# Wide attention of a two-layer decoder: the products with the values moved ahead of the next queries

**Trace summary.** How to read it: one execution, slowest core, us unless ns; L and a number is a source line. 1 busy time by engine, 2 the same in 40 slices (tenths; PEclk the granted TensorE clock), 3 DMA queues, 4 the chain that set the end, 5 groups by cost and what they waited for, 6 DMA issues and landing times.

```text
span 197.9 us, 4272 instructions; the slowest of 8 cores (195.5 to 197.9 us)
## 1 busy us (share of the span) xinstructions
PE 176.8 (89%) x1653; PEld 120.5 (61%) x1653; DVE 138.5 (70%) x352; ACT 89.6 (45%) x183; POOL 83.2 (42%) x113
## 2 busy tenths in 40 slices
PE   6997879788989789999986769999999999999991
PEld 5576656445645569558864324544465669889991
DVE  7666656478878765977678849888898585626163
ACT  3075964515503732927344687677665600010000
POOL 8846626899212010000025279767878731000002
PEclk9999999999999966999999999999999999999999
DMA  5899996000000000000000000000000000000000
GB/s 96 224 226 298 372 315 244 11 0 3 3 0 0 0 2 3 0 0 3 3 3 0 0 0 0 3 0 2 2 3 0 0 3 0 0 3 0 0 0 27
DMA packets 2037, 9.15 MB, mean 46 GB/s; under 512 B 353, under 2 KB 866, under 8 KB 1762
## 3 DMA queue, kind: packets, MB, share of 16 engines
q1 hardware_dynamic: 2018, 8.89, 15.4%
HBM read 8.76 MB, written 0.13 MB: 45 GB/s over the span
## 4 chain that ended last, share of the span: by engine, by line
PE 70%; DVE 13%; ACT 7%; issue 3%; DMA 3%; POOL 2%; SPq 1%; POOLq 0%; DVEq 0%
PE PS L1028 7%; PE PS L912 7%; PE PS L902 4%; PE PS L505 3%; PE PS L465 3%; PE PS L903 3%; DMA R<-in_rows 3%; PE PS L609 3%; PE PS L1045 3%; PE PS L928 2%; PE PS L420 2%; DVE NMP L1586 2%; PE PS L514 2%; PE PS L409 2%; PE PS L436 2%
## 5 line engine op out<-in xcount | busy, mean ns | idle before, releaser
L1354 POOL TENSOR_TENSOR SM<-SM,powm 128x1 f32<-128x1 f32 (+2 forms) x12 | 7.3, 611 | 49.3 <-DVE SM L1527 49.3
L1996 DVE TENSOR_REDUCE NMW<-PS 128x1 f16<-128x512 f32 x32 | 20.7, 687 | 6.3 <-PE PS L884 5.7
L1293 ACT ACTIVATE AREA<-PS,LN_LIFT 128x512 f32<-128x512 f32 x32 | 20.3, 685 | 6.7 <-PE PS L903 3.7
L1494 POOL TENSOR_TENSOR VP<-VP,AREA 128x512 f32<-128x512 f32 x16 | 20.3, 1271 | 6.0 <-ACT AREA L1293 5.2
L1073 ACT ACTIVATE AREA<-PS,LN_LIFT 128x512 f32<-128x512 f32 (+1 forms) x24 | 14.6, 633 | 18.1 <-PE PS L469 10.9
L1586 DVE TENSOR_REDUCE NMP<-PS 128x4 f16<-128x512 f32 (+2 forms) x24 | 14.4, 625 | 4.7 <-PE PS L437 4.6
L912 PE MATMUL PS<-AREA,VX 128*64 128x256 f32 x128 | 15.5, 384 | 0.0
L1353 POOL TENSOR_TENSOR SM<-SM,powm 128x1 f32<-128x1 f32 x2 | 1.1, 548 | 32.8 <-DVE SM L1527 32.8
L2009 DVE RECIPROCAL V<-PS 128x256 f32<-128x256 f32 x8 | 14.1, 1758 | 1.1 <-PE PS L921 0.8
L1028 PE MATMUL PS<-AREA,W 128*128 128x256 f32 x64 | 14.3, 379 | 0.0
L902 PE MATMUL PS<-AREA,KHL 128*128 128x512 f16 x32 | 12.3, 385 | 2.1 <-ACT AREA L1286 2.1
(11 more groups left out here) (320 smaller groups left out, 423.0 us busy)
## 6 DMA issues: line engine op xcount, KB each, us to landing
W<-in_w SPq DMA_DIRECT2D x1, 3460.0 KB, 29.5
W<-in_w SPq DMA_DIRECT2D x1, 1888.0 KB, 18.4
AREA<-in_convrows SPq DMA_DIRECT2D x1, 768.0 KB, 12.8
AREA<-in_w SPq DMA_DIRECT2D x1, 512.0 KB, 8.3
R<-in_rows SPq DMA_DIRECT2D x1, 512.0 KB, 10.0
W<-in_w SPq DMA_DIRECT2D x1, 416.0 KB, 13.6
W<-in_w SPq DMA_DIRECT2D x1, 259.0 KB, 6.6
W<-in_w SPq DMA_DIRECT2D x1, 256.0 KB, 2.8
```

The costliest lines, as they stand in the source:

```text
L1293: f(PX[:, c % 2, kt, :], bank(3 + (NK * c + kt) % 2), ACT.Exp, scale=float(XD) ** -0.5, bias=LN_LIFT[:]).then_inc(*did("px"))
L1494: g_.tensor_tensor(XS[:, c % 2], XS[:, c % 2], PX[:, c % 2, kt], ALU.add).then_inc(*did("xadd" if kt == NK - 1 else None))
L1996: v.tensor_reduce(NMW[:, c, m:m + 1], bank(1 + n % 2 if n else 3), AX.X, ALU.max, negate=True).then_inc(*did("xmax"))
```

**Old kernel.**

| what | value |
|---|---|
| median of 3 runs | 199.24 us |
| profiled execution, its own time | 199.63 us |
| its span on the slowest core | 197.9 us (cores 195.5 to 197.9) |
| TensorE matmuls, busy | 176.8 us, 89% |
| VectorE, busy | 138.5 us, 70% |
| ScalarE, busy | 89.6 us, 45% |
| GpSimd, busy | 83.2 us, 42% |
| chain that ended last, by engine | PE 70%, DVE 13%, ACT 7%, issue 3%, DMA 3% |
| value products (line 912), 128 matmuls | 15.5 us busy |
| wide attention, first score to first score of chunks 3, 4, 5 | 128.28, 134.48, 140.70 us |

**Reference program.**

```python
def _L1_xattn_ref(x, context, ln_g, ln_b, cln_g, cln_b, Wq, Wkv, Wo, Wff1, Wff2):
    scale = DIM_HEAD ** (-0.5)
    xn = layer_norm(x, ln_g, ln_b)
    cn = layer_norm(context, cln_g, cln_b)
    q = (xn @ Wq).reshape(b, n, HEADS, DIM_HEAD).transpose(0, 2, 1, 3) * scale
    kv = cn @ Wkv
    k, v = (kv[..., :DIM_HEAD], kv[..., DIM_HEAD:])
    sim = jnp.einsum('bhid,bjd->bhij', q, k)
    attn = jax.nn.softmax(sim, axis=-1)
    out = jnp.einsum('bhij,bjd->bhid', attn, v)
    out = out.transpose(0, 2, 1, 3).reshape(b, n, INNER) @ Wo
    ff = xn @ Wff1
    h, gate = (ff[..., :FF_INNER], ff[..., FF_INNER:])
    out = out + jax.nn.silu(gate) * h @ Wff2
    return out
```

**Patch.** In TensorE's turn c, for c of 1 and more, `wide_weigh(c - 1)` is called between `wide_scores(c, 1)` and `wide_q(c + 2)` (or `wide_ff`, in the last two turns) instead of after the second `wide_max_pair`. The programs of the other engines are the same, and so is every operation.

```diff
@@ -967,6 +967,8 @@
                 wide_scores(c, 1)
                 if c == 0:
                     wide_max_pair(1, 2)
+                else:
+                    wide_weigh(c - 1)
                 if c + 2 < NP:
                     wide_q(c + 2)
                 else:
@@ -977,8 +979,6 @@
                     wide_max_pair(c + 1, 2)
                 elif c:
                     wide_ff(2)
-                if c:
-                    wide_weigh(c - 1)
                 if c:
                     wide_sums(c - 1)
                 if c + 1 < NP:
```

**Predicted.** The prediction took TensorE's loop through VectorE and ScalarE to set the period, 7.2 us against 6.22. About 1.0 us in each of six chunks, 6.0, plus 1.2 in the last: 199.2 + 7.2 = 206.4 us, range 203.6 to 208.6.

**After the run.** Change in run time: +8.0%.

The changed kernel is slower by 8.0%: the ratio of its time to the time before is 1.0796, with a 95% interval of 1.0729 to 1.0863. The kernel before has a median of 199.48 us over 6 runs; the range of the prediction ended at 208.6 us. The span of core 4 is 209.7 us where it was 195.8.

The account below looks back on a forecast made before the run.

Parts of the forecast that it names:

- the loop that was forecast: Wide attention: TensorE's order loops through VectorE and ScalarE, 5.6 us without the products, 7.2 with them moved in.
- The direction: Whole kernel: slower by over 2%, given a chance of 0.90.
- the first mechanism: Wide attention: products, about 1.8 us, hide VectorE's reductions and ScalarE's exponentials; moved, they stand in the loop.
- The term of that loop: Chunks 1 to 6: 5.6 us plus 1.8, less at most 0.2, is 7.2; about 1.0 us lost in each.
- ScalarE's own path: Each chunk: queries 2.7 us after first score, halves from 3.3, two exponentials, row's copy; about 7.1 us in all.
- VectorE's work fits.: Wide attention, each chunk: VectorE's work fits within the lengthened period of 7.2 us; no size of its own given.
- VectorE's round of reductions, low halves, reciprocal and normalisation: Strongest way to no loss: this round keeps the period near 6.3 us, kernel 200 us; within 2% had 0.08.
- the last part: Last chunk: third and fourth exponentials and GpSimd's additions 1 to 1.5 us later, last denominators wait; 1.2 us more.

**Why the prediction was wrong.**

**What was measured.** The products with the values (`wide_weigh`) were moved to stand ahead of the queries in each turn of wide attention, with no work added. The kernel became 8.0% slower (ratio 1.0796, 1.0729 to 1.0863); 206.4 us had been forecast for 199.24, a loss of 7.2 us. The slowdown has two causes. From the first score of chunk 1 to the sum with the residual, core 4 took 49.56 us before and 64.65 changed, 15.1 more. Of these, 9.3 us come from the loop that was forecast: the products no longer run while VectorE reduces the maxima, but stand in the path to the next row of maxima. The other 5.8 us, the main cause of the shortfall, come from a wait that the forecast left out: the products now wait for VectorE's normalised output of the chunk before.

**The direction and the first mechanism were right.** The prediction said that the products, in their old place, run while VectorE reduces the second pair of maximum products and ScalarE exponentiates, and that moved they lengthen the loop first score, products, queries, scores 2 and 3, second pair, reductions, row of maxima, its copy, next first score. TensorE now waits 1.03 us in every turn ahead of the row of maxima, where it had none before in turns 1 to 6.

**The term of that loop was a little small.** It was put at 7.2 us, a loss of 1.0 a turn. With the wait for the normalised output out of the way, after VectorE's normalisation was moved ahead of its low halves of the queries and again after the reciprocal was shortened as well, the period in the middle turns was 7.39 us in both kernels, against 6.21 before: 1.18 us. Its parts in the first of these two, core 4: first score to products 0.96, products to queries 1.88, queries to reductions 1.92, reductions to row 1.34, row to next first score 1.28. The prediction had put the products at 1.8, where they delayed the queries by 1.96 (0.96 + 1.88 against 0.88), and it took off 0.2 from queries to reductions, where it was 0.13 (2.05 to 1.92). ScalarE's own path (high halves, two exponentials, then the copy of the row) is as long, as forecast: in the kernel with the normalisation first its exponentials end at 141.57 and the row's products at 141.60, and the copy starts at 141.65. Which of the two would set the period alone was not separated.

**The step that failed: "VectorE's work fits."** It was judged by the length of VectorE's work against the period, and not by what waits for it. The products of a chunk ask for the normalised output of the chunk before, because both use one half of one PSUM bank. In the trace before, that output was ready 1.15 us after a turn's first score; the products started 2.8 us after that score, and no wait could be seen. Moved to where the queries started, 0.88 us after the score, they must wait. And the wait feeds itself: late products make a late second pair, late reductions, low halves, reciprocal (1.76 us) and normalisation, and so the next output is late. That closes a second loop of 8.39 us, a full 1.0 us longer than the first, and it sets the period. VectorE is busy 5.5 us of those 8.39, so the length of its work said nothing about this. The prediction did name VectorE's round of reductions, low halves, reciprocal and normalisation, but as the way to a smaller loss, at a period near 6.3 us. That round became the limit because the products, the queries and scores 2 and 3 now lie in it too.

**The main cause of the shortfall is that wait; it is shown.** With nothing changed in the new kernel but the order on VectorE, the normalisation ahead of the low halves (0.88 us), the period falls from 8.39 to 7.39 us and the kernel to 207.39 us, a ratio of 1.0441. From the first score of chunk 1 to the sum with the residual, on core 4, it took 49.56 us before, 64.65 changed, 58.82 with the normalisation first. So 5.8 of the 15.1 us come from the wait for the normalised output (1.0 in each of turns 2 to 6, 0.8 in the last part), and 9.3 from the loop that was predicted, where 7.2 were forecast (7.3 in the six turns against 6.0, 2.0 in the last part against 1.2). The kernel before was not run with that VectorE order, so the split takes it that the order is worth nothing there; TensorE had no wait for the normalised output in that trace. A shorter reciprocal on top gave nothing more (ratio 1.0466). The one turn that has no such wait, that of the first chunk's products, took 7.17 us in the changed kernel too.

**The last part was under-sized too.** The prediction gave 1.2 us to chunk 7 and what follows. It cost 2.0 us even without the wait (14.30 against 12.32 us from chunk 7's first score to the sum with the residual) and 2.8 with it. In the trace before, the third exponential of chunk 7 starts 2.37 us after the first score (153.42 against 151.05), in the run with the normalisation first 4.63 us after it (162.13 against 157.50): 2.3 later, where 1 to 1.5 had been assumed. GpSimd's additions follow it, and TensorE's last denominators wait for these. Kernel before, then the one with the normalisation first:

```profile
153.42 1.26 ACT L1293 ACTIVATE AREA<-PS,LN_LIFT 128x512 f32<-128x512 f32 x2
...
158.31 0.42 PE L921 MATMUL PS<-VP,ONE 128*64 128x256 bf16 x4
```

```profile
162.13 1.26 ACT L1293 ACTIVATE AREA<-PS,LN_LIFT 128x512 f32<-128x512 f32 x2
...
166.75 0.42 PE L921 MATMUL PS<-VP,ONE 128*64 128x256 bf16 x4 [1.50 <-POOL VP L1496]
```

The last denominators start 7.26 us after that first score in the one and 9.25 in the other, which is the 2.0 us.

**What the trace's label said and what it was.** Of the waits ahead of the products the summary gives 13.2 us to ScalarE's exponentials and 1.2 us to VectorE's normalisation. In the turn shown they ended within 0.1 us of each other (138.69 and 138.60), and the label took the later. The code asks for the exponentials of the chunk before, which ended at 135.86, some 2.9 us ahead of the products; and in the run with the normalisation first the products started at 136.08 while that turn's exponentials ran until 137.02. The normalisation was the cause.

**Why the wait cannot simply be taken out.** The products of chunks 0 to 6 all write one half of PSUM bank 5, and the normalisation of the chunk before reads that half, so they would overwrite values not yet read. Other columns of the same bank would not help either, as the reciprocal and the normalisation read in it: the Trainium skill, page "PSUM — Partial Sum Buffer", section "PSUM bank collisions raise a hardware error", says that two engines must not be in the same bank and quadrant at once, even at other columns. No run here shows such a collision. A second bank for every other chunk's values and denominators was not tried: all eight banks are in use.

**What to carry to other kernels.**

When an operation is moved earlier on one engine, list every semaphore that it asks for, also those that cost nothing where it stands now, and read from the trace when each is signalled relative to the new place: here the normalised output was ready 1.15 us into the turn, against a new place at 0.88. If the operation itself lies ahead of what signals it in the next round, being late closes a loop; add up that loop whole, since its length, and not the first lateness of 0.3 us, is the new period. The label for what ended a wait named the wrong engine here, where two ended within 0.1 us; the code's own wait, or a run that moves one of the two, decides.

**What the runs showed of the hardware.**

VectorE's reciprocal is far dearer than its neighbours: 1.76 us for 128x256 elements and 0.55 us for 128x64, while the multiplication of 128x256 behind it takes 0.42 us. From the two sizes each further column costs (1.76 - 0.55) / 192 = 6.3 ns, an estimate. And TensorE on core 4, busy for 84% of the changed kernel's span instead of 90%, kept a granted clock of 1.00, the 2.4 GHz level, over the whole of the turns compared (112 to 178 us), as it did before (113 to 164 us). So none of the 15.1 us lost there is the clock's.
